# Dividing attention outputs by their softmax sums: 32x32 block transposes on VectorE in place of products on TensorE

## The chip, the core and the metric

One Trainium2 chip; the kernel is one program on one of its cores. The metric is the device time of one execution in microseconds (us); lower is better. The core has five engines that run side by side, each with its own queue in program order, tied by semaphores: TensorE (PE; PEld is its weight load), VectorE (DVE), ScalarE (ACT), GpSimd (POOL) and SyncE (SP). SBUF is the memory on the core; PSUM holds what TensorE writes.

## The reference, cut to what matters

The program is a network of two layers on 2048 tokens of width 256, with a context of 1601 rows. It has three attentions of 16 heads, with feed-forward and expert parts between them that the change does not touch.

```python
# first attention: queries from x, keys and values from the context
scores = jnp.einsum('bhqd,bhkd->bhqk', qh, kh) * scale
attn = jax.nn.softmax(scores, axis=-1)
out = jnp.einsum('bhqk,bhkd->bhqd', attn, vh)
...
# second attention (a1: y = x, causal) and third (a2: y = the context, not causal)
a = jax.nn.softmax(jnp.einsum('bhsd,bhtd->bhst', q, k) * D ** (-0.5), axis=-1)
if causal:
    s, t = (a.shape[-2], a.shape[-1])
    mask = (jnp.arange(t)[None, :] > jnp.arange(s)[:, None]).astype(a.dtype)
    a = a * mask
o = jnp.einsum('bhst,bhtd->bhsd', a, v)
```

In the second attention the mask comes after the softmax: the masked exponentials still count in the sum by which a row is divided.

## The kernel before, in words

Heads are taken in four groups of four (HG = 4), queries in four chunks of 512 (CH = 512, four blocks of 128, TPC = 4). An attention is thus a row of 16 chunks (n = 0 to 15), and each chunk runs over the key tiles of 128: 13 in the first and third attention, 16 in the second. The first attention (names that begin with `xa_`, function `attention`, about 60 to 722 us) and the other two (names with `a_`, function `attention_stacked`, the second from 1225 to 2248 us, the third from about 2400 to 3300) are written apart but work alike.

For one chunk and one key tile TensorE makes the scores of four heads (`sc`; "s" units, L851, L1372), ScalarE their exponentials (`e`, L693, L1218), TensorE the products with the values, summed over the key tiles in one PSUM tile (`po`, four heads in slots of 32 partitions; L887, L1395). The divisor is the sum of the exponentials. In the first attention it is one more row of the same product. In the other two it is a product with ones into `pd` (L1413, L1416), and GpSimd first adds key tiles together (`part_sum`, L1175, L1177), so that fewer products are needed. In the second attention the key tiles before the diagonal are "passed": they are masked out altogether, and only their sums are wanted; ScalarE leaves these in `span_sum` by the way (L1215), one column for each 128 queries and head, and no product with values follows.

Beside the scores of chunk n runs the preparation of chunk n + 1: products for the maximum of each row of scores (L864, L1338) go to PSUM buffers (two double ones `mx` in `attention`, three or, in the second attention, four `wb` in `attention_stacked`), and VectorE reduces each to a maximum (`part_max`, L757, L1266). TensorE must wait with the next such product until VectorE has freed a buffer, and everything behind that product in its queue waits too.

A finished chunk n - 1 is divided during chunk n. ScalarE copies `po` (and `pd`) to SBUF as `oc` (and `dc`; L743, L1187, L1189). Then, by units that also take one of the buffers `mx` or `wb`:

- "divisors": four fp32 products with columns of the identity (eight instructions in the trace, L939, L1345) turn the sums of 4 heads x 512 queries into a tile of 128 x 16; VectorE takes the reciprocal (L781, L1279). In the second attention a chunk with passed tiles first gets the total of `span_sum` (L1274) and adds it (L1276).
- First attention: "spread", a copy on ScalarE that repeats each inverse 32 times (L735); "divide", four products with the identity (L945) that bring the inverses back into the layout of `oc`.
- Second and third attention: "invert", a transpose by TensorE (L1348) and a copy by VectorE (L1282); "divide", four products with `pick_head`, a constant selector that GpSimd makes at the beginning (L1354).
- VectorE multiplies `oc` in SBUF by that tile in PSUM into `ot` (L800, L1286).

The order of all this is written out by hand. In `attention` each key tile of chunk n has a place in the list `lone`, and the three units of chunk n - 1 stand at places LEAD + 2 to LEAD + 4. In `attention_stacked` the list `work` holds the maxima of the next chunk, and the three units are put in at positions 24, 29 and 34; the list is then dealt out over the key tiles. Chunks 14 and 15 are divided after the last tile (the end of `order`, the list `after`). One list sets the order for every engine.

Of the kernel before, what the change touches and what calls it, by code (L numbers as in the profile page):

```python
# [357 lines left out]
def attention(nc, a, name, wq, wk, wv, wqs, wks, wvs, extra, xq, nkq, xk, nkk, nkeys, dk, causal, ot, ones, bq=None, bk=None, bv=None, ering=4, ones_at=None):  # L358
# [95 lines left out]
    for n in range(NC):  # L454
# [10 lines left out]
        if 0 < n < NC - 1:  # L465
            lone[LEAD + 2], lone[LEAD + 3], lone[LEAD + 4] = [(u, n - 1) for u in ("divisors", "spread", "divide")]
# [3 lines left out]
    for m in range(nkt * NC + 1):  # L470
# [25 lines left out]
    by_dve = ("pair", "divisors", "divide") + (("v",) if bv is not None else ())  # L496
# [9 lines left out]
    with ctx:  # L506
# [17 lines left out]
        inverse = sb("inverse", [P, TPC, HG])  # L524
        spread = sb("spread", [P, TPC, HG, SLOT])
# [15 lines left out]
        total_step, inverse_ready, inverse_spread, o_taken = sem("total_step"), sem("inverse_ready"), sem("inverse_spread"), sem("o_taken")  # L541
# [124 lines left out]
        def _(act):  # L666
            for u in order:
# [3 lines left out]
                if u[0] == "s":  # L671
# [12 lines left out]
                    if passed(n, kt):  # L684
                        if kt == 0 and n >= 2:


                            act.wait_ge(m_taken, m_at[("divisors", n - 2)] + 1)
# [41 lines left out]
                elif u[0] == "spread":  # L730
                    act.wait_ge(inverse_ready, u[1] + 1)
                    if u[1]:

                        act.wait_ge(m_ready, m_at[("divide", u[1] - 1)] + 1)
                    act.activation(spread[:, :, :, :], inverse[:, :, :].unsqueeze(3).to_broadcast([P, TPC, HG, SLOT]),  # L735
                                   ACT.Copy).then_inc(inverse_spread, 1)
# [12 lines left out]
        def _(dve):  # L749
            steps = 0  # L750
            for i, u in enumerate(order):
# [15 lines left out]
                elif u[0] == "divisors":  # L767
                    if u[1]:

                        dve.wait_ge(inverse_spread, u[1])  # L770
                    n, den = u[1], src[:, 0, :TPC * HG].rearrange("p (t j) -> p t j", j=HG)
                    if passed(n, 0):

                        dve.wait_ge(s_taken, s_at[("s", n, TPC * (n % NCH) - 1, HG - 1)] + 1)
                        dve.tensor_reduce(total[:, :, :], span_sum[:, n % 2, :, :, :n % NCH], AX.X, ALU.add).then_inc(total_step, 1)
                        dve.wait_ge(total_step, steps + 1)
                        dve.tensor_tensor(total[:, :, :], total[:, :, :], den, ALU.add).then_inc(total_step, 1)
                        dve.wait_ge(total_step, steps + 2)
                        steps += 2
                        den = total[:, :, :]  # L780
                    dve.reciprocal(inverse[:, :, :], den).then_inc(inverse_ready, 1)  # L781
                    dve.wait_ge(inverse_ready, n + 1)
                    dve.sem_inc(m_taken, 1)
# [13 lines left out]
                elif u[0] == "divide":  # L797
                    g, o = u[1] // NCH, CH * (u[1] % NCH)
                    dve.wait_ge(o_taken, NCOPY * u[1] + 1)
                    dve.tensor_tensor(ot[:, g, o:o + CH], oc[:, :], src[:, 0, :], ALU.mult).then_inc(m_taken, 1)  # L800

        @block.tensor
        def _(pe):
# [109 lines left out]
            for u in order:  # L913
# [20 lines left out]
                elif u[0] == "divisors":  # L934

                    pe.wait_ge(o_taken, NCOPY * (u[1] + 1))
                    pick = a["ident"][:, :].rearrange("p (j d) -> p j d", d=SLOT)[:, :, den_at]
                    for t in range(TPC):
                        last = pe.matmul(tile_of("m", u)[:, 0, HG * t:HG * t + HG], dc[:, P * t:P * t + P], pick, start=True, stop=True)  # L939
# [10 lines left out]
def attention_stacked(nc, a, name, wqs, wks, wvs, extra, xq, nkq, xk, nkk, nkeys, scale, causal, ot, ones, bq=None, bk=None, bv=None, ering=4, ones_at=None):  # L950
# [109 lines left out]
    with ctx:  # L1060
# [164 lines left out]
        def _(dve):  # L1225
# [74 lines left out]
            for u in order:  # L1300
                take(u)
# [1707 lines left out]
```

## Time and profile before

| what | value |
|---|---|
| three runs | 3876.47, 3884.2, 3910.75 us (median 3884.2) |
| profiled execution, its span | 3882.5 us |
| TensorE busy | 3392.2 us (87% of the span) |
| VectorE busy | 2480.8 us (64%) |
| ScalarE busy | 1950.3 us (50%) |
| GpSimd busy | 1423.1 us (37%) |

The profile describes one execution, and its span runs from the first to the last instruction; the times of the runs are taken around a whole execution. The execution with the profile has no time of its own beside its span, so the span stands against the median. Shares are means over stages with different limits. PEclk in the rows is the clock that TensorE was granted, as a share of full speed.

### The profile page before, as it was taken

The page shows a single profiled execution, that of the slowest core. Times are in us where ns is not written, and L with a number is a line of the kernel's source. Part 1 is how long each engine was busy: PE and PEld are TensorE (multiplying, and loading weights), DVE is VectorE, ACT ScalarE, POOL GpSimd, SP SyncE. Part 2 cuts the span into 40 slices and gives each one's busy share as a digit, 9 for nine tenths or more (in the row PEclk, how much of TensorE's full clock was granted, in tenths as well). Part 3 has the DMA queues.
Part 4 walks back from the last instruction along what each step waited for, and adds up shares of the span by engine and source line. Part 5 has one row for each costly group of instructions (what it writes and reads, how often), then busy time and mean ns, then how long its engine had stood idle before and what let it go on. Part 6 is the DMA issues. An engine that isn't in the chain of part 4 may idle for free. (4 is left out here: it accounts for less than half of the span.)

```text
span 3882.5 us, 65515 instructions
## 1 busy us (share of the span) xinstructions
PE 3392.2 (87%) x22711; PEld 1574.6 (41%) x22711; DVE 2480.8 (64%) x4757; ACT 1950.3 (50%) x3913; POOL 1423.1 (37%) x719
## 2 busy tenths in 40 slices
PE   5999999725994899999999986899999998969998
PEld 2333333414773233333332264233333232657776
DVE  5877687374114778777787355777777772555665
ACT  2777777421112257566666733255555555423443
POOL 2000000253222241434226140366666666505553
PEclk7999899866997799999999887799999999969999
DMA  1000000177772100100000030100000000437445
GB/s 58 11 15 10 13 6 6 66 271 257 229 241 91 33 13 9 25 6 17 17 9 5 1 107 23 39 14 17 14 15 14 8 9 1 130 112 258 93 83 116
DMA packets 163212, 239.02 MB, mean 62 GB/s; under 512 B 35859, under 2 KB 132826, under 8 KB 155994
## 3 DMA queue, kind: packets, MB, share of 16 engines
q1 hardware_dynamic: 142698, 209.40, 16.9%
q0 software_dynamic: 19056, 24.88, 3.5%
q8 instruction: 176, 2.88, 0.3%
q14 instruction: 130, 1.06, 0.1%
q10 hardware_dynamic: 1152, 0.79, 0.1%
HBM read 136.44 MB, written 68.92 MB: 53 GB/s over the span
## 5 line engine op out<-in xcount | busy, mean ns | idle before, releaser
L1266 DVE TENSOR_REDUCE a_part_max<-a_wb 128x1 f32<-128x512 f32 (+1 forms) x2048 | 1162.0, 625 | 232.3 <-PE a_wb L1338 221.7
L1218 ACT ACTIVATE a_e<-a_sc 128x512 f32<-128x512 f32 (+1 forms) x1472 | 795.2, 599 | 693.2 <-PE a_sc L1372 686.3
L1177 POOL TENSOR_TENSOR a_part_sum<-a_part_sum,a_e 128x2048 f32<-128x2048 f32 x160 | 724.6, 4528 | 103.3 <-ACT a_e L1218 87.1
L1338 PE MATMUL a_wb<-a_ks,a_qs 96*128 96x512 f16 (+1 forms) x2048 | 738.9, 372 | 26.5 <-DVEq L1246 9.5
L1372 PE MATMUL a_sc<-a_qs,a_ks 97*128 97x512 f16 (+1 forms) x1472 | 545.7, 384 | 11.7 <-DMA a_qs<-a_neg_max 8.1
L757 DVE TENSOR_REDUCE xa_part_max<-xa_mx 128x2 f32<-128x802 f32 x512 | 471.4, 986 | 128.1 <-PE xa_mx L864 125.4
L693 ACT ACTIVATE xa_e<-xa_sc 128x512 f32<-128x512 f32 (+1 forms) x832 | 445.6, 597 | 130.2 <-PE xa_sc L851 122.7
L1338 PEld LDWEIGHTS a_wb<-a_ks,a_qs 96*128 96x128 f16 x2048 | 200.6, 98 | 620.6 <-DVE a_part_max L1266 451.6
L1395 PE MATMUL a_po<-a_e,a_v 128*32 128x512 f32 (+1 forms) x2432 | 324.0, 605 | 1.9 <-ACT a_dc L1189 1.0
L1166 POOL TENSOR_TENSOR a_em<-a_e,a_later 128x512 f32<-128x512 f32 x64 | 80.9, 1265 | 579.1 <-issue 365.8
L887 PE MATMUL xa_po<-xa_e,xa_v 128*32 128x256 f32 (+1 forms) x3328 | 269.5, 396 | 7.5 <-ACT xa_oc L743 2.6
L1215 ACT ACTIVATE a_e<-a_sc 128x512 f32<-128x512 f32 x384 | 223.4, 646 | 29.4 <-PE a_sc L1369 28.5
L1372 PEld LDWEIGHTS a_sc<-a_qs,a_ks 97*128 97x128 f16 (+1 forms) x1472 | 145.5, 100 | 175.3 <-ACT a_e L1218 65.2
L864 PE MATMUL xa_mx<-xa_khi,xa_qhi 32*128 32x401 f16 x1024 | 180.1, 351 | 19.7 <-DVE xa_part_max L757 15.3
L1416 PE MATMUL a_pd<-a_e,ones 128*32 128x512 f32 (+1 forms) x1440 | 193.0, 608 | 0.0
L2607 POOL DMA_INDIRECT routed_sums<-moe_ye,moe_ids x79 | 140.1, 1773 | 141.2 <-DVE moe_ye L2750 136.7
L851 PE MATMUL xa_sc<-xa_qs,xa_ks 49*128 49x512 f16 (+1 forms) x832 | 176.7, 393 | 12.6 <-DMA xa_qs<-xa_neg_max 12.6
L2646 PE MATMUL moe_g<-wall,moe_xt 128*128 (+1 forms) x666 | 171.5, 315 | 1.0 <-ACT moe_xt L2698 0.8
L2646 PE MATMUL moe_up<-wall,moe_xt 128*128 (+1 forms) x666 | 169.8, 314 | 0.0
L635 POOL CAST xa_qhi<-xa_raw 128x512 f16<-128x512 f32 x16 | 9.8, 610 | 429.4 <-ACT xa_raw L705 421.7
L1369 PE MATMUL a_sc<-a_ks,a_qs 97*128 97x512 f16 x384 | 149.1, 407 | 8.8 <-ACT a_e L1215 7.1
L1175 POOL COPY a_part_sum<-a_e 128x2048 f32<-128x2048 f32 x28 | 52.9, 1890 | 278.2 <-ACT a_e L1218 270.7
(362 smaller groups left out, 4589.5 us busy)
## 6 DMA issues: line engine op xcount, KB each, us to landing
experts_w_up<-in_we SPq DMA_DIRECT2D x32, 1024.0 KB, 6.5
wall<-expert_halves SPq DMA_DIRECT2D x18, 1088.0 KB, 7.1
experts_w_down<-in_we SPq DMA_DIRECT2D x32, 512.0 KB, 6.0
a_qs<-a_stage SPq DMA_DIRECT2D x360, 32.0 KB, 1.9
moe_xr<-sorted_rows SPq DMA_DIRECT2D x79, 136.5 KB, 2.1
a_ks<-a_stage SPq DMA_DIRECT2D x336, 32.0 KB, 1.9
choose_whole<-in_wm SPq DMA_DIRECT2D x18, 544.0 KB, 9.0
expert_halves<-choose_cut SPq DMA_DIRECT2D x18, 544.0 KB, 8.3
```

Of the source, the lines that this page charges most:

```text
L693: act.activation(e[:r, m % ering, j, :], src[:r, :], ACT.Exp, scale=scale).then_inc(s_taken, 1)
L757: dve.tensor_reduce(part_max[:, 2 * h:2 * h + 2, t, c], src[:, :, :mxw], AX.X, ALU.max).then_inc(m_taken, 1)
L887: last = pe.matmul(po[h:h + SLOT, q], w, e[:r, m % ering, j, q], start=(kt == first and part == 0), stop=stop)
L1177: pool.tensor_tensor(part_sum[:, :, :], part_sum[:, :, :], tile, ALU.add).then_inc(pool_added, 1)
L1215: act.activation(e[:, m % ering, j, :], sc[(HG * m + j) % NSC][:, :], ACT.Exp, scale=scale, accum_out=span_sum[:, n % 2, t, j, c:c + 1]).t ...
L1218: act.activation(e[:r, m % ering, j, :], sc[(HG * m + j) % NSC][:r, :], ACT.Exp, scale=scale).then_inc(exp_done, 1)
L1266: dve.tensor_reduce(part_max[:, j, t, k:k + 1], src[:, :mxw], AX.X, ALU.max).then_inc(unit_taken, 1)
L1338: last = pe.matmul(dst[:, :mxw], qs[:STACK, j, n % NQ, P * t:P * t + P], ks[:STACK, g % 2, j, mxs[k]:mxs[k] + mxw], start=True, stop=True)
L1372: pe.matmul(sc[i % NSC][:r, :], ks[:STACK + 1, n // NCH % 2, j, P * kt:P * kt + r], qs[:STACK + 1, j, n % NQ, :], start=True, stop=True).t ...
L1395: last = pe.matmul(po[h:h + SLOT, :], w, e[:r, m % ering, j, :], start=(kt == first), stop=stop)
L1416: last = pe.matmul(pd[h:h + SLOT, :], ones[:r, :SLOT], e[:r, m % ering, j, :], start=(kt == first), stop=(kt == nkt - 1))
L2646: last = pe.matmul(dst[:, :], xt[j % 2][:, px, k, :], weights(u, pw, off + EI * k, EI), start=(k == 0 and px == 0 and pw == 0), stop=(k == ...
```

## The change

The division of a chunk becomes one unit "norm", on VectorE alone, with all operands in SBUF. VectorE transposes `dc` in blocks of 32x32 (`turned`), so that the sums stand in one column of each block; takes the reciprocal of these 128 x 16 values; transposes them back, each repeated 32 times, into the layout of `oc`; and multiplies. The units "divisors", "spread", "invert" and "divide" and the selector `pick_head` go. "norm" takes no buffer `mx` or `wb`. It stands where "divide" stood: at LEAD + 4 in `attention`, at position 34 in `attention_stacked`.

In the second attention a chunk with passed tiles has two more units: "total" at position 22 (VectorE sums `span_sum` and multiplies it by a small mask `in_block`) and "carry" at 28 (four small products on TensorE with `fold`, which sum over the parts of 32 queries into the layout of the turned sums; VectorE copies the result and later adds it). GpSimd makes `in_block`, VectorE `fold`, once. ScalarE's copies and passed exponentials now wait for the semaphores `divided` and `total_ready`.

The core of the diff (the helper `over` repeats along a new last axis):

```diff
@@ attention @@
-            lone[LEAD + 2], lone[LEAD + 3], lone[LEAD + 4] = [(u, n - 1) for u in ("divisors", "spread", "divide")]
+            lone[LEAD + 4] = ("norm", n - 1)
...
-    order += [("divisors", NC - 2), ("spread", NC - 2), ("divide", NC - 2), ("out", NC - 1),
-              ("divisors", NC - 1), ("spread", NC - 1), ("divide", NC - 1)]
+    order += [("norm", NC - 2), ("out", NC - 1), ("norm", NC - 1)]
...
-                        act.wait_ge(m_taken, m_at[("divide", n - 1)] + 1)
+                        act.wait_ge(divided, n)
                     act.activation(oc[:, :], po[:, :], ACT.Copy).then_inc(o_taken, 1)
...
-                elif u[0] == "divide":
-                    g, o = u[1] // NCH, CH * (u[1] % NCH)
-                    dve.wait_ge(o_taken, NCOPY * u[1] + 1)
-                    dve.tensor_tensor(ot[:, g, o:o + CH], oc[:, :], src[:, 0, :], ALU.mult).then_inc(m_taken, 1)
+                elif u[0] == "norm":
+                    n = u[1]
+                    g, o = n // NCH, CH * (n % NCH)
+                    dve.wait_ge(o_taken, NCOPY * (n + 1))
+                    dve.transpose(turned[:, :], dc[:, :]).then_inc(norm_step, 1)
+                    dve.wait_ge(norm_step, 3 * n + 1)
+                    dve.reciprocal(inverse[:, :], turned[:, :].rearrange("p (b r) -> p b r", r=SLOT)[:, :, den_at]).then_inc(norm_step, 1)
+                    dve.wait_ge(norm_step, 3 * n + 2)
+                    dve.transpose(turned[:, :].rearrange("p (b r) -> p b r", r=SLOT), over(inverse[:, :], SLOT)).then_inc(norm_step, 1)
+                    dve.wait_ge(norm_step, 3 * n + 3)
+                    dve.tensor_tensor(ot[:, g, o:o + CH], oc[:, :], turned[:, :], ALU.mult).then_inc(divided, 1)
...
@@ attention_stacked @@
-            work[24:24], work[29:29], work[34:34] = [("divisors", n - 1)], [("invert", n - 1)], [("divide", n - 1)]
+            work[34:34] = [("norm", n - 1)]
+            if passed(n - 1, 0):
+                work[22:22], work[28:28] = [("total", n - 1)], [("carry", n - 1)]
...
-    after = [(u, n) for n in (NC - 2, NC - 1) for u in ("divisors", "invert", "divide")]
+    after = [(u, n) for n in (NC - 2, NC - 1) for u in ("total", "carry", "norm") if u == "norm" or passed(n, 0)]
...
+                dve.tensor_reduce(total[:, :, :], span_sum[:, n % 2, :, :, :n % NCH], AX.X, ALU.add).then_inc(total_ready, 1)
...
+                dve.tensor_tensor(by_block[:, :, :, :],
...
+                elif u[0] == "carry":
                     dve.wait_ge(unit_ready, i + 1)
...
+                    dve.tensor_copy(divisor[:, :], src[:, :HG * TPC]).then_inc(unit_taken, 1)
...
+                    if n in carry_at:
+                        dve.wait_ge(unit_taken, number[("carry", n)] + 1)
+                        dve.tensor_tensor(divisor[:, :], divisor[:, :], den, ALU.add).then_inc(norm_step, 1)
...
+                elif u[0] == "carry":
+                    pe.wait_ge(fold_made, 1)
+                    pe.wait_ge(blocks_ready, carry_at[u[1]] + 1)
+                    for j in range(HG):
+                        last = pe.matmul(dst[SLOT * j:SLOT * j + SLOT, :HG * TPC], fold[:, :],
+                                         by_block[:, j, :, :].rearrange("p t u -> p (t u)"), start=True, stop=True)
```

## Rows read from the trace of the kernel before

**Rows 1.** Windows: stretch, length, busy us (instructions) by engine, PEclk, DMA share, GB/s.
```profile
214.00:252.00 38.00, 37.47 (x335) 12.80 (x333) 28.74 (x34) 28.89 (x56) 5.31 (x6) 1.00 0.05 12
1497.50:1533.50 36.00, 34.55 (x159) 10.74 (x159) 31.10 (x55) 30.34 (x98) 0.45 (x1) 1.00 0.05 12
2700.00:2750.00 50.00, 48.77 (x290) 15.46 (x292) 36.79 (x74) 28.52 (x54) 33.13 (x8) 1.00 0.10 22
```

**Rows 2.** Timeline, first attention: start us, length us, engine, line, operation, out<-in.
```profile
249.68 1.06 PE L939 MATMUL xa_mx<-ident,xa_oc 128*128 128x4 f32 x8
...
256.04 1.16 PE L945 MATMUL xa_mx<-ident,xa_spread 128*128 128x128 f32 x8
```

**Rows 3.** Timeline, third attention (TensorE, GpSimd), and GpSimd in the second (1579.35).
```profile
2701.79 1.06 PE L1345 MATMUL a_wb<-ident,a_dc 128*128 128x4 f32 x8
2702.71 0.38 PE L1372 MATMUL a_sc<-a_qs,a_ks 97*128 97x512 f16 x1
...
2704.28 9.20 POOL L1177 TENSOR_TENSOR a_part_sum<-a_part_sum,a_e 128x2048 f32<-128x2048 f32 x2 [2.83 <-ACT a_e L1218]
2704.40 0.28 PE L1348 MATMUL a_wb<-ident,a_inverse 128*16 128x128 f32 x1
2704.61 1.07 PE L1395 MATMUL a_po<-a_e,a_v 128*32 128x512 f32 x8
...
2707.27 1.15 PE L1354 MATMUL a_wb<-a_inverse_t,a_pick_head 16*128 16x128 f32 x8
2708.35 1.07 PE L1395 MATMUL a_po<-a_e,a_v 128*32 128x512 f32 x8
...
1579.35 32.58 POOL L1177 TENSOR_TENSOR a_part_sum<-a_part_sum,a_e 128x2048 f32<-128x2048 f32 x7 [3.10 <-ACT a_e L1218]
```

**Rows 4.** Timeline, the ends of the first, second and third attention.
```profile
709.50 1.05 PE L939 MATMUL xa_mx<-ident,xa_oc 128*128 128x4 f32 x8
...
720.34 0.69 DVE L800 TENSOR_TENSOR ot<-xa_oc,xa_mx 128x512 f32<-128x512 f32 x1 [2.89 <-PE xa_mx L945]
...
2234.73 1.06 PE L1345 MATMUL a_wb<-ident,a_dc 128*128 128x4 f32 x8
...
2247.10 0.69 DVE L1286 TENSOR_TENSOR a_ot<-a_oc,a_wb 128x512 f32<-128x512 f32 x1 [2.22 <-PE a_wb L1354]
...
3286.31 1.87 PE L1345 MATMUL a_wb<-ident,a_dc 128*128 128x4 f32 x8
...
3298.74 0.69 DVE L1286 TENSOR_TENSOR a_ot<-a_oc,a_wb 128x512 f32<-128x512 f32 x1 [2.22 <-PE a_wb L1354]
```

**Rows 5.** Timeline, VectorE and GpSimd between the attentions, 817 to 834 us.
```profile
817.60 11.49 POOL L1786 TENSOR_TENSOR router_cut<-router_whole,router_cut 128x1088 f16<-128x1088 f32 x5
822.29 2.50 DVE L1932 TENSOR_TENSOR router_pr<-router_pr,router_m 128x512 f32<-128x512 f32 x1
...
831.85 0.69 DVE L1946 TENSOR_TENSOR router_pr<-router_pr,router_mask 128x512 f32<-128x512 f32 x1
...
833.19 0.42 DVE L1948 TENSOR_SCALAR router_mask<-router_mask 128x512 f32<-128x512 f32 x1
```

**Rows 6.** Groups by line and shape: xcount | busy us, mean ns | idle before, releaser.
```profile
L1266 DVE TENSOR_REDUCE a_part_max<-a_wb 128x1 f32<-128x401 f32 x1024 | 520.9, 568 | 119.7 <-PE a_wb L1338 114.2
L757 DVE TENSOR_REDUCE xa_part_max<-xa_mx 128x2 f32<-128x802 f32 x512 | 471.4, 986 | 128.1 <-PE xa_mx L864 125.4
...
L743 ACT ACTIVATE xa_oc<-xa_po 128x512 f32<-128x512 f32 x16 | 9.6, 603 | 3.1 <-DVE ot L800 3.0
...
L1279 DVE RECIPROCAL a_inverse<-a_total 128x16 f32<-128x16 f32 x12 | 3.0, 253 | 0.4
```

**Rows 7.** Timeline at two gaps of TensorE, and a window of it (PEclk fourth).
```profile
444.75 0.92 PE L887 MATMUL xa_po<-xa_e,xa_v 128*32 128x256 f32 x8 [0.29 <-DVE xa_part_max L757]
...
448.00:452.00 4.00, 4.00 (x26) 0.50 0.05 7
...
3282.74 1.94 PE L1413 MATMUL a_pd<-a_part_sum,ones 128*32 128x512 f32 x8 [3.50 <-POOL a_part_sum L1177]
```

More of the change, by code:

```diff
@@ L489, in attention @@
             order.append(("out", n - 1))
-    order += [("divisors", NC - 2), ("spread", NC - 2), ("divide", NC - 2), ("out", NC - 1),
-              ("divisors", NC - 1), ("spread", NC - 1), ("divide", NC - 1)]
+    order += [("norm", NC - 2), ("out", NC - 1), ("norm", NC - 1)]
     by_act = ("k", "q", "s", "turn") + (("v",) if bv is None else ())
-    by_dve = ("pair", "divisors", "divide") + (("v",) if bv is not None else ())
+    by_dve = ("pair",) + (("v",) if bv is not None else ())
     s_at = {u: i for i, u in enumerate(u for u in order if u[0] in by_act)}
@@ L685, in _ @@
                         if kt == 0 and n >= 2:
-                            act.wait_ge(m_taken, m_at[("divisors", n - 2)] + 1)
+                            act.wait_ge(divided, n - 1)
                         c, t = kt // TPC, kt % TPC
@@ L749, in _ @@
         def _(dve):
-            steps = 0
             for i, u in enumerate(order):
@@ L1184, in copy_sums @@
                 if n:
-                    act.wait_ge(unit_taken, number[("divide", n - 1)] + 1)
+                    act.wait_ge(divided, n)
                 act.activation(oc[:, :], po[:, :], ACT.Copy).then_inc(o_taken, 1)
@@ new lines, in take @@
+                    dve.tensor_copy(divisor[:, :], src[:, :HG * TPC]).then_inc(unit_taken, 1)
+                elif u[0] == "norm":
+                    n = u[1]
+                    g, o = n // NCH, CH * (n % NCH)
+                    dve.wait_ge(o_taken, NCOPY * (n + 1))
+                    dve.transpose(turned[:, :], dc[:, :]).then_inc(norm_step, 1)
+                    steps = sum(4 if k in carry_at else 3 for k in range(n)) + 1
+                    dve.wait_ge(norm_step, steps)
+                    den = turned[:, :].rearrange("p (b r) -> p b r", r=SLOT)[:, :, 0]
+                    if n in carry_at:
+                        dve.wait_ge(unit_taken, number[("carry", n)] + 1)
+                        dve.tensor_tensor(divisor[:, :], divisor[:, :], den, ALU.add).then_inc(norm_step, 1)
+                        steps += 1
+                        dve.wait_ge(norm_step, steps)
+                        den = divisor[:, :]
+                    dve.reciprocal(inverse[:, :], den).then_inc(norm_step, 1)
+                    dve.wait_ge(norm_step, steps + 1)
+                    dve.transpose(turned[:, :].rearrange("p (b r) -> p b r", r=SLOT), over(inverse[:, :], SLOT)).then_inc(norm_step, 1)
+                    dve.wait_ge(norm_step, steps + 2)
+                    dve.tensor_tensor(ot[:, g, o:o + CH], oc[:, :], turned[:, :], ALU.mult).then_inc(divided, 1)
@@ L1298, in take @@
                     dve.sem_inc(unit_taken, 1)
+            if causal:
+                dve.tensor_reduce(fold[:, :], a["ident"][:, :].rearrange("p (b i) -> p i b", i=SLOT), AX.X, ALU.add).then_inc(fold_made, 1)
             for u in order:
-                take(u)
+                if u[0] == "total":
+                    carry_sums(u[1])
+                else:
+                    take(u)
         @block.tensor
```

126 lines of the change are left out of this document (39 added, 87 removed).

## The prediction

> **What bounds the kernel now.** I read the share of busy time by stretch first [rows 1], because the three attentions have different limits. In the stretch of the first attention TensorE is busy 37.47 of 38 us, VectorE 28.74, GpSimd 5.31. In the third, TensorE is busy 48.77 of 50, VectorE 36.79, GpSimd 33.13. So TensorE sets the pace there and VectorE follows at three quarters. In the middle of the second attention, where a chunk's key tiles are only summed and not multiplied by values, TensorE (34.55 of 36), VectorE (31.10) and ScalarE (30.34) take turns, and work taken off one is worth little. Next I read the order of time around one division in the first [rows 2] and the third attention [rows 3], because queues are in order: what matters is what stands behind a product on TensorE, and behind a wait on VectorE. Last come the three ends [rows 4], where nothing else runs and the whole division chain is on the path.
>
> **What the change takes off TensorE.** First attention: the eight "divisors" products hold it from 249.68 to about 250.67 (1.06 with the last one's drain, 0.07 of that overlapped), and the "divide" products from 256.04 for 1.08 in the same way [rows 2]: 2.07 us a chunk. Third: divisors 2701.79 to 2702.71 (0.92), turn 2704.40 to 2704.61 (0.21), divide 2707.27 to 2708.35 (1.08) [rows 3]: 2.21 a chunk. Fourteen of 16 chunks are divided inside the loop: 14 x 2.07 = 29.0 us and 14 x 2.21 = 30.9 us. Second attention: the same 2.21, but only in the seven inner chunks whose division falls among multiplied tiles (four with n%4 = 1, three with n%4 = 0); in the other seven it falls among summed tiles and I count nothing. There 7 x 2.21 = 15.5, less three carries of 0.6 us: 13.7 us. (A carry is eight products of 16 columns in four column groups; its dear end is the 0.92 of the divisors, its cheap end nothing.) Together 73.6 us. ScalarE's spread copy goes too; it is busy 28.89 of 38 us [rows 1], so I count nothing. GpSimd's selector constants and their successors, and the one fold reduction, lie before the loops, behind loads: nothing. No DMA is added or moved.
>
> **What it puts on VectorE.** A division becomes transpose, reciprocal, transpose, multiply in one unbroken piece, where before it was short pieces with maxima between. No row shows a VectorE transpose. The nearest are 128x512 instructions of one element at a time, 0.69 us [rows 5], and that is what I take; the cheap end is the 0.42 us of the SBUF-to-SBUF scalar instruction [rows 5], the dear end two passes, 1.38. The reciprocal of 128x16 takes 0.253 us [rows 6]. With 0.03 between dependent steps the block is 0.69 + 0.25 + 0.69 + 0.69 + 0.1 = 2.4 us (2.6 with the extra addition of a carry). VectorE has the time; but while it is in the block nobody empties the PSUM buffers of the maxima, and scores and value products stand behind the maxima in TensorE's queue.
> First attention, two buffers: TensorE stops at the third pair until the block and one pair (0.986 us [rows 6]) are done, 3.4 us; it would have issued that pair some 2.1 us on (512 pairs in 16 chunks [rows 6], so 32 in a chunk of 38 us, 1.2 us apart, the first already out). Stall 1.3 us a chunk, bounds 0.5 and 2.1: 14 x 1.3 = 18 us given back.
>
> **The collision with GpSimd.** The old multiplication read one operand from PSUM; the new one reads two from SBUF. What that costs beside GpSimd has a witness: the 128x512 multiplication at L1932 took 2.50 us while GpSimd ran five subtractions without a pause from 817.60 on, and the same kind of instruction at L1946 took 0.69 with GpSimd idle [rows 5]. The 1.81 us between them is the rest of a GpSimd instruction of about 2.3 us.
> The Trainium skill (SBUF — State Buffer, section Who interferes with whom) says that a VectorE instruction with two SBUF inputs and a GpSimd one that reads SBUF exclude each other, the later one waiting for the whole of the earlier. It speaks against this change, and the row agrees; without it the third attention would come out as in the first rival.
> In the third attention GpSimd adds key tiles 2 and 3 from 2704.28 for 9.20 us without a pause [rows 3]. VectorE comes to the new division where the old multiplication stood (just after 2708.42, when the divide's last product ended), 4.2 us after the first add began, less 1.3 for the turn and divide products no longer in front, plus about 1.2 for two maxima that the shorter list puts in front (0.568 each [rows 6]): about 4.1, at most 4.7. The multiplication is ready 1.7 later, at 5.8 to 6.4, when the second add (4.6 to 9.2) has just begun. It waits some 3.2 us, and the block is 1.7 + 3.2 + 0.7 = 5.6 us. With three buffers TensorE gets three maxima with their scores out (some 0.4 us apart, 1.3 us) and in half of the chunks a value product of 1.0 us; then it waits for the block and one maximum: 5.6 + 0.57 - 1.8 = 4.4, say 4.3 us a chunk: 14 x 4.3 = 60 us. Bounds: 0.4 if the multiplication goes straight through, 5.8 if it meets the beginning of an add.
> Second attention: in the four inner chunks with n%4 = 1 GpSimd has only the short masks of the diagonal at that place, stall 0.5 each, 2 us. In the three with n%4 = 0 its seven adds without a pause begin at 1579.35 [rows 3], where the division falls; there both the carry's addition and the multiplication read two SBUF operands and can each meet one: some 2.3 + 3.3 us of wait, a block of 8, a stall of 6 each, 18 us. Together 20 (bounds 2 and 30).
>
> **The ends.** First attention: from 709.50 to 720.34 + 0.69 = 721.03, 11.5 us [rows 4]. After the change chunk 14 is divided in VectorE's idle time during chunk 15, and what is left is a copy on ScalarE (0.6 [rows 6]) and the block (2.4) with 0.3 of hand-over: 3.3, a gain of 8.2. Third: 3286.31 to 3299.43, 13.1; left are two such copies (1.2), the block and the hand-overs, 3.9: a gain of 9.2. Second: 2234.73 to 2247.79, 13.1; but there the carries of chunks 14 and 15 stand behind the last tile on TensorE, and the copy of chunk 15 waits for the division of chunk 14: 0.9 + 2.6 + the longer of copies and carry (1.9) + 2.6 + hand-overs, 8.5: a gain of 4.5. Together 22 us.
>
> **The clock.** A stall lasts long enough to matter for TensorE's clock. After 3.50 us without work at 3282.74 the first products ran at half their former pace [rows 7], and in the first attention the granted clock was 0.50 (1.2 of 2.4 GHz) through 448 to 452 us, some 3 us after a gap of only 0.29 us at 444.75 [rows 7]. So some of the 17 long stalls (14 + 3) will lower it. I take half of them at 1.5 us each, a few microseconds at the lower level: 13 us; the cheap end is nothing, the dear end is the second rival.
>
> **The sum.** -73.6 - 22 + 18 + 60 + 20 + 13 = +15.4 on the span of 3882.5: 3898. Around the span lies 1.7 us as the median of the runs (3884.2) has it, so 3900 us, 0.4% over the median. The runs shown spread from 3876 to 3911, so I call a difference under 1% (39 us) no change that can be told here.
>
> **The rivals.**
> First, the block does not meet GpSimd, because the multiplication comes between two adds or the two engines do not exclude each other here. For it: in the first attention, with GpSimd busy 5.31 of 38 us, nothing is met. Against it: L1932, and a position fixed by the order from chunk to chunk. Then the third attention stalls 14 x 0.8 = 11, the second 4, and the clock holds: -73.6 - 22 + 18 + 11 + 4 = -63, 3821 us.
> The Trainium skill's page VectorE: DVE Perf Modes (section Rules for kernel authors) recommends VectorE as the fastest place for 32x32 transposes. It prices the instruction alone; it would have this rival win, and no row here shows the instruction.
> Second, on the slow side: the stalls of about 4.3 us in the third attention lower the clock in nearly every chunk, as the 3.50 us at its end did. It decides from a length of stall that lies somewhere between the 0.29 us behind which the clock fell by itself and the 3.50 us behind which the first products were slow [rows 7]. The price of one is 5 us (some 13 us at 0.50 at the ratio of eight such products' 1.07 us [rows 3] and 1.94 us [rows 7] would lose some 6): 17 x 5 = 85 in place of 13: 3972 us.
> Third, the change does not bring what it says because TensorE is not the pace even in the first and third attention: its busy time counts drains, and VectorE's maxima run back to back in bursts. Then half of the 59.9 us is lost (or the transposes take two passes, which costs 14 x 1.38 in the first and about 10 us in the second attention, and nothing in the third, where it is hidden in the wait): 3930 us.
>
> **How the numbers follow.** Forecast 0.55, with a range of its own from 3860 to 3945; first rival 0.15; second 0.20; third 0.10. Range for 8 in 10: 3840 to 3970; below lie most of the first rival, above the dear half of the second. Faster by over 1%: 0.13, the first rival; slower by over 1% (over 3923): the second rival, most of the third and the top of the forecast, 0.31; between: 0.56.
>
> **What would show it.** In the trace after: no divisors, turn or divide products; transposes of about 0.69 us; multiplications of about 0.69 in the first attention but of 3 to 5 us in the third, each ending when a GpSimd add ends; behind them TensorE idle for 3 to 5 us before a maximum, released by VectorE; the ends 8, 4 and 9 us shorter. I am wrong if the third attention's multiplications last 0.69, if TensorE's idle time behind the block is under 1 us, or if the granted clock there is much below 1.

## The result, and the profile after

The changed kernel takes 3941.1 us in the median of 4 runs (3932.4 to 3950.4), the kernel before 3880.3 (4 runs beside them); the ratio is 1.0145, 95% interval 1.0112 to 1.0178. That is slower by more than the 1% that was set as the bound, inside the range of 3840 to 3970 and 41 us above the predicted 3900. The profiled execution has a span of 3940.2 us against 3882.5: +57.7.

First the division's own instructions, in the groups by line and shape of the changed kernel (count | busy us, mean ns | idle before), and the group of the products for the maxima, whose idle time is TensorE's wait, after (L1335) and before (L1338):

```profile
L1276 DVE TENSOR_TENSOR a_ot<-a_oc,a_turned 128x512 f32<-128x512 f32 x32 | 71.8, 2244 | 1.1
L1274 DVE STREAM_TRANSPOSE a_turned<-a_inverse 128x512 f32<-128x512 f32 x32 | 22.8, 711 | 1.1
L1262 DVE STREAM_TRANSPOSE a_turned<-a_dc 128x512 f32<-128x512 f32 x32 | 22.4, 701 | 50.9 <-ACT a_dc L1160 50.9
L781 DVE TENSOR_TENSOR ot<-xa_oc,xa_turned 128x512 f32<-128x512 f32 x16 | 11.1, 692 | 0.6
...
L1335 PE MATMUL a_wb<-a_ks,a_qs 96*128 96x512 f16 (+1 forms) x2048 | 762.8, 383 | 120.0 <-DVE a_part_max L1254 101.0 <-DVEq L1234 9.8 <-DMA a_qs<-a_stage 6.1
...
L1338 PE MATMUL a_wb<-a_ks,a_qs 96*128 96x512 f16 (+1 forms) x2048 | 738.9, 372 | 26.5 <-DVEq L1246 9.5 <-DVE a_part_max L1266 8.3 <-DMA a_qs<-a_stage 6.0
```

A transpose takes 0.70 or 0.71 us, as taken. The multiplication takes 0.69 in the first attention and 2.24 in the mean of the other two. TensorE's idle time before the products for the maxima was 26.5 us and is 120.0; 101.0 of that ended when VectorE finished a maximum (8.3 before).

Where the 57.7 us lie is read from the timeline, at the last multiplication of each attention (for before [rows 4]) and the first maxima of the second and third. In the changed kernel:

```profile
690.57 0.69 DVE L781 TENSOR_TENSOR ot<-xa_oc,xa_turned 128x512 f32<-128x512 f32 x1
...
1242.12 4.27 DVE L1254 TENSOR_REDUCE a_part_max<-a_wb 128x1 f32<-128x512 f32 x7 [1.36 <-PE a_wb L1335]
...
2255.11 0.69 DVE L1276 TENSOR_TENSOR a_ot<-a_oc,a_turned 128x512 f32<-128x512 f32 x1
...
2446.32 3.95 DVE L1254 TENSOR_REDUCE a_part_max<-a_wb 128x1 f32<-128x401 f32 x8 [5.93 <-PE a_wb L1335]
...
3355.50 0.69 DVE L1276 TENSOR_TENSOR a_ot<-a_oc,a_turned 128x512 f32<-128x512 f32 x1
```

and the same two first maxima before:

```profile
1262.47 3.68 DVE L1266 TENSOR_REDUCE a_part_max<-a_wb 128x1 f32<-128x512 f32 x6 [1.50 <-PE a_wb L1338]
...
2438.51 3.95 DVE L1266 TENSOR_REDUCE a_part_max<-a_wb 128x1 f32<-128x401 f32 x8 [5.84 <-PE a_wb L1338]
```

| stage | before, us | after, us | difference | forecast (clock apart) |
|---|---|---|---|---|
| to the end of the first attention | 721.0 | 691.3 | -29.8 | -19.2 |
| to the second's first maxima | 541.4 | 550.9 | +9.4 | 0 |
| second attention | 985.3 | 1013.7 | +28.4 | +1.8 |
| to the third's first maxima | 190.7 | 190.5 | -0.2 | 0 |
| third attention | 860.9 | 909.9 | +49.0 | +19.9 |
| rest | 583.1 | 584.0 | +0.9 | 0 |

The forecast column is the prediction's own terms; its 13 us for the clock belong to the second and third attention. The +9.4 lies in router and expert work that the change doesn't touch; in the kernels below, which leave that stretch alone too, it takes 535 to 554 us, so 9 us is within its chance.

The windows say what kind of time it is. Each covers 14 chunks of the first, second and third attention, from ScalarE's copy of chunk 0 to that of chunk 14 (stretch, length, busy us and count by engine, PEclk, DMA share, GB/s). Before:

```profile
126.00:682.00 556.00, 547.28 (x4904) 191.26 (x4902) 426.92 (x494) 416.44 (x791) 34.50 (x42) 0.98 0.04 10
1387.00:2190.00 803.00, 765.67 (x4557) 258.84 (x4554) 617.02 (x1029) 518.63 (x1260) 277.26 (x108) 1.00 0.05 12
2541.00:3243.00 702.00, 687.22 (x4136) 221.10 (x4135) 506.68 (x1006) 404.88 (x756) 470.23 (x112) 1.00 0.05 12
```

After:

```profile
126.00:661.00 535.00, 525.32 (x4680) 162.49 (x4678) 443.79 (x522) 411.32 (x778) 34.48 (x42) 0.96 0.04 10
1366.00:2205.00 839.00, 767.69 (x4402) 239.51 (x4402) 661.49 (x1066) 518.68 (x1261) 277.16 (x108) 0.96 0.05 11
2549.00:3310.00 761.00, 687.27 (x3904) 199.08 (x3900) 562.67 (x1020) 405.62 (x757) 470.10 (x112) 0.95 0.05 11
```

In the third attention TensorE has some 230 instructions fewer, yet is busy as long as before: what the products gave (30.9 us by the forecast) the lower clock (0.95 in place of 1.00) took back. Its idle time went from 14.8 to 73.7 us: +58.9, where the stalls were put at 60. In the first, idle time rose by 1.0, not by 18. In the second it rose by 34.0, not by 20, and the clock fell too.

One chunk of the third attention in the timeline:

```profile
2669.76 9.20 POOL L1148 TENSOR_TENSOR a_part_sum<-a_part_sum,a_e 128x2048 f32<-128x2048 f32 x2 [2.00 <-ACT a_e L1190]
...
2674.54 0.70 DVE L1262 STREAM_TRANSPOSE a_turned<-a_dc 128x512 f32<-128x512 f32 x1
...
2675.57 0.71 DVE L1274 STREAM_TRANSPOSE a_turned<-a_inverse 128x512 f32<-128x512 f32 x1
2676.31 3.19 DVE L1276 TENSOR_TENSOR a_ot<-a_oc,a_turned 128x512 f32<-128x512 f32 x1
...
2680.05 0.34 PE L1335 MATMUL a_wb<-a_ks,a_qs 96*128 96x401 f16 x1 [3.57 <-DVE a_part_max L1254]
...
2681.68 1.94 PE L1404 MATMUL a_pd<-a_e,ones 128*32 128x512 f32 x8
```

The multiplication begins beside the second of GpSimd's two additions (the first line holds both), ends at 2679.50, 0.54 us after it (2678.96), and so did most of its 0.69 us of work behind it. Meanwhile no maximum is taken, TensorE stands for 3.57 us, and soon after, eight products take 1.94 us, where eight of that shape take 1.07 at full clock [rows 3, 7]. The 13 other inner chunks are alike: multiplications of 2.4 to 4.0 us, gaps of 3.1 to 4.9.

In the second attention, at a division among summed tiles (the first four lines) and at one whose carry's addition and multiplication both meet additions (the others):

```profile
1446.43 0.71 DVE L1274 STREAM_TRANSPOSE a_turned<-a_inverse 128x512 f32<-128x512 f32 x1
...
1447.18 0.69 DVE L1276 TENSOR_TENSOR a_ot<-a_oc,a_turned 128x512 f32<-128x512 f32 x1
...
1448.53 0.61 PE L1335 MATMUL a_wb<-a_ks,a_qs 96*128 96x512 f16 x1 [1.35 <-DVE a_part_max L1254]
...
1560.64 9.15 POOL L1148 TENSOR_TENSOR a_part_sum<-a_part_sum,a_e 128x2048 f32<-128x2048 f32 x2 [2.29 <-ACT a_e L1190]
...
1561.80 3.40 DVE L1268 TENSOR_TENSOR a_divisor<-a_divisor,a_turned 128x16 f32<-128x16 f32 x1
...
1566.27 4.07 DVE L1276 TENSOR_TENSOR a_ot<-a_oc,a_turned 128x512 f32<-128x512 f32 x1
...
1571.00 0.61 PE L1335 MATMUL a_wb<-a_ks,a_qs 96*128 96x512 f16 x1 [7.90 <-DVE a_part_max L1254]
```

An addition of 16 columns takes 3.40 us, because it waits as the multiplication does. At the summed tiles VectorE waits for nothing, the block is 2.7 us long and TensorE's gap only 1.35; but the window behind it shows the granted clock at about half for 10 us:

```profile
1438.00:1448.00 10.00, 8.44 (x36) 2.07 (x36) 9.12 (x18) 10.00 (x36) 0.00 (x0) 1.00 0.09 22
1448.00:1458.00 10.00, 9.44 (x33) 2.48 (x33) 8.20 (x13) 4.55 (x8) 2.21 (x2) 0.52 0.00 1
```

### The profile page after: what moved, and what is told of

Read it like the earlier page. It is cut to its first block and busy times, and to the rows that moved or that the text cites. A ratio compares the mean times of both kernels' runs of the same rounds, so it can differ in the third digit from the quotient of the medians.

```text
span 3940.2 us, 64014 instructions
## 1 busy us (share of the span) xinstructions
PE 3361.1 (85%) x22007; PEld 1491.6 (38%) x22007; DVE 2602.9 (66%) x4846; ACT 1943.1 (49%) x3897; POOL 1420.3 (36%) x716
## 5 line engine op out<-in xcount | busy, mean ns | idle before, releaser
L1335 PE MATMUL a_wb<-a_ks,a_qs 96*128 96x512 f16 (+1 forms) x2048 | 762.8, 383 | 120.0 <-DVE a_part_max L1254 101.0
L1360 PE MATMUL a_sc<-a_qs,a_ks 97*128 97x512 f16 (+1 forms) x1472 | 559.4, 395 | 11.9 <-DMA a_qs<-a_neg_max 8.0
L1335 PEld LDWEIGHTS a_wb<-a_ks,a_qs 96*128 96x128 f16 x2048 | 203.2, 99 | 752.0 <-DVE a_part_max L1254 558.8
L1383 PE MATMUL a_po<-a_e,a_v 128*32 128x512 f32 (+1 forms) x2432 | 334.3, 622 | 2.3 <-ACT a_dc L1160 1.2
L1404 PE MATMUL a_pd<-a_e,ones 128*32 128x512 f32 (+1 forms) x1440 | 203.4, 638 | 0.0
```

The lines of the kernel that those rows point to most:

```text
L1335: last = pe.matmul(dst[:, :mxw], qs[:STACK, j, n % NQ, P * t:P * t + P], ks[:STACK, g % 2, j, mxs[k]:mxs[k] + mxw], start=True, stop=True)
L1360: pe.matmul(sc[i % NSC][:r, :], ks[:STACK + 1, n // NCH % 2, j, P * kt:P * kt + r], qs[:STACK + 1, j, n % NQ, :], start=True, stop=True).t ...
L1383: last = pe.matmul(po[h:h + SLOT, :], w, e[:r, m % ering, j, :], start=(kt == first), stop=stop)
L1404: last = pe.matmul(pd[h:h + SLOT, :], ones[:r, :SLOT], e[:r, m % ering, j, :], start=(kt == first), stop=(kt == nkt - 1))
```

## The experiments

Ratios are against runs of the kernel before on the same chip, whose medians were 3880 to 3887 us. The theory to test: the loss is the wait of VectorE's instructions with two operands in SBUF for a GpSimd addition; the wait makes the block long, TensorE stands, the clock falls. The rivals: the unbroken block is enough by itself; GpSimd slows VectorE in another way; TensorE isn't the pace.

**The first attention alone.** `attention` as changed, `attention_stacked` as before.

> The change in the first attention alone; the second and third divide as before. Theory (the loss is the multiplication that waits for GpSimd in the other two): the first attention ends near 691 us instead of 721, as in the changed kernel, and the rest is as before: a span of 3882.5 - 30 = 3853 us. If the stretch between the first and the second attention really got 9 us longer through the change and not by chance, 3862. Rival (the parts are coupled: work pulled forward in one stage is lost in the next): above 3870.

Measured: 3857.6 us (8 runs), ratio 0.993 (0.9898 to 0.9963). The windows of the second and third attention are those of before (804 and 702 us), and the stretch between first and second took 544 us. The parts don't touch each other: the change gains in the first attention and loses in the other two. (The median lies between the theory's two values; the rival's, above 3870, is out.)

**The third attention's division early.** Only the place changes.

```diff
-            work[34:34] = [("norm", n - 1)]
+            at = 34 if causal else 20
+            work[at:at] = [("norm", n - 1)]
```

> The changed kernel with the division of the third attention at position 20 of the list in place of 34, that is right behind ScalarE's two copies and before GpSimd's first copy and additions. Nothing else changes. Theory (the wait for a GpSimd addition makes the block long, the long stall lowers the clock): the multiplication takes 0.69 us, the block 2.5, TensorE's gap about 1 us, the clock holds, and the third attention gets some 78 us shorter than in the changed kernel (from +49 to -29 against before): 3862 us. Rival (the unbroken block of 2.5 us is enough to lower the clock, wait or no wait): the gap is 1 to 2 us, the clock still falls in most chunks, 3890 us. Second rival (TensorE is not the pace, so products taken off it are worth nothing): not under 3890 even with the clock held.

Measured: 3862.7 us (8 runs), ratio 0.9932 (0.9897 to 0.9966). Its window of the third attention:

```profile
2540.00:3224.00 684.00, 660.17 (x3900) 193.14 (x3898) 521.99 (x1020) 404.96 (x757) 470.54 (x112) 1.00 0.05 12
```

77 us shorter than after the change: 50 of idle time (23.8 left) and 27 of busy time, for the clock holds at 1.00. The same instructions in another place gain 18 us against the kernel before, though the second attention's loss is still in it; TensorE is the pace.

**Early in the second too.**

```diff
-            work[34:34] = [("norm", n - 1)]
+            work[20:20] = [("norm", n - 1)]
             if passed(n - 1, 0):
-                work[22:22], work[28:28] = [("total", n - 1)], [("carry", n - 1)]
+                work[8:8], work[14:14] = [("total", n - 1)], [("carry", n - 1)]
```

> As the run before, and in the second attention too the division stands at position 20 (the total of the passed sums at 8, the carry at 14). Theory: the blocks of 9 us in that attention become 2.7, their gaps of 7.9 us about 1, and the second attention gets 40 us shorter than in the changed kernel: 3822 us. Rival (the short gaps of 1.36 us there, which also were followed by a lower clock, are enough, and there are more of them now): 3850 us.

Measured: 3842.7 us (4 runs), ratio 0.9884 (0.9825 to 0.9942). The theory missed, the rival was near. The window of the second attention:

```profile
1370.00:2192.00 822.00, 768.92 (x4402) 241.44 (x4400) 645.90 (x1066) 520.42 (x1261) 277.30 (x108) 0.96 0.05 11
```

No block meets an addition there any more (2.5 to 2.7 us each), and still the clock is at 0.96: ten of the fourteen leave gaps of 1.8 to 2.3 us, and behind each of the ten the granted clock fell. In this attention the unbroken block alone is enough.

**GpSimd's additions in quarters**, the division at its place:

```diff
-                            pool.tensor_tensor(part_sum[:, :, :], part_sum[:, :, :], tile, ALU.add).then_inc(pool_added, 1)
+                            for j in range(HG):
+                                last = pool.tensor_tensor(part_sum[:, j, :], part_sum[:, j, :], tile[:, j, :], ALU.add)
+                            last.then_inc(pool_added, 1)
```

> The changed kernel with each of GpSimd's additions of 128x2048 cut into four of 128x512, in the second and third attention; the division stays where it is. Theory (VectorE's instruction with two operands in SBUF waits for the whole of the GpSimd instruction that runs): a wait is now at most one quarter, some 1.2 us, the multiplications take 0.7 to 1.9 us, TensorE's gaps fall from 4.6 to about 2, and the time falls by two thirds of what the move to position 20 brings: 3860 us. Rival (GpSimd slows VectorE as long as it runs at all, by sharing and not by exclusion): multiplications still of about 3 us, 3940 us. If the cut makes GpSimd's additions much dearer, it falls behind and the time rises beyond 3940.

Measured: 3861.7 us (8 runs), ratio 0.9952 (0.9921 to 0.9984). The multiplication's line (shortest, median and longest in ns), GpSimd's, and the window of the third attention:

```profile
L1278 DVE TENSOR_TENSOR a_ot<-a_oc,a_turned x32: 691/818/1611, 1378.2 to 3278.4; 128x512 f32<-128x512 f32 x32
```

```profile
L1149 POOL TENSOR_TENSOR a_part_sum<-a_part_sum,a_e x640: 1252/1269/1769, 1316.3 to 3270.5; 128x512 f32<-128x512 f32 x160
```

```profile
2515.00:3229.00 714.00, 671.07 (x3902) 196.54 (x3898) 529.45 (x1020) 404.29 (x756) 518.15 (x406) 0.98 0.05 12
```

The longest multiplication falls from 4.07 to 1.61 us: one quarter (1.27) at most. It is the whole instruction that is waited for, not GpSimd's work as such. Four quarters cost GpSimd 5.1 us in place of 4.5, and some wait in their turn (1.77): each of the 17 that took over 1.7 us began while a multiplication was still running.

**GpSimd's additions left out.** A copy and the semaphore stay, so the sums lack those tiles.

```diff
-                            pool.tensor_tensor(part_sum[:, :, :], part_sum[:, :, :], tile, ALU.add).then_inc(pool_added, 1)
+                            pool.sem_inc(pool_added, 1)
```

> The changed kernel, division at position 34 as it stands, but GpSimd's additions in the second and third attention are left out (its copy stays, so the sums lack those key tiles). Theory (without a GpSimd addition there is nothing to wait for): the multiplications take 0.69 us, the blocks 2.5, TensorE's gaps in the third attention fall from 4.6 to about 1.5 us, and the clock falls seldom: 3860 us, as with the additions cut in four (3861.7). Rival (position 34 is bad by itself, whatever GpSimd does): gaps of 3 us and more, 3900 us.

Measured: 3841.5 us (2 runs), ratio 0.9893 (0.983 to 0.9956), faster than the theory's 3860. Multiplication, second and third attention:

```profile
L1276 DVE TENSOR_TENSOR a_ot<-a_oc,a_turned x32: 691/692/821, 1397.7 to 3268.6; 128x512 f32<-128x512 f32 x32
```

```profile
1378.00:2193.00 815.00, 762.57 (x4406) 239.12 (x4403) 639.70 (x1066) 519.29 (x1261) 91.65 (x67) 0.97 0.05 12
2537.00:3229.00 692.00, 657.37 (x3902) 194.95 (x3898) 521.53 (x1020) 403.48 (x756) 26.51 (x14) 1.00 0.05 12
```

In the third attention a block at position 34 that meets no addition costs (34.6 - 14.8) / 14 = 1.4 us of idle time a chunk, and the clock holds. Against the changed kernel it gives the price of the wait: 39 us of idle time, and 687.27 - 657.37 = 29.9 us of busy time from the clock, 2.1 us a chunk. The second attention is still 12 us longer than before (815 against 803), with no addition to meet: there the block itself costs.

**One operand in PSUM.** The turn back goes to a buffer `wb`, which "norm" takes in turn with the maxima.

```diff
-                    dve.transpose(turned[:, :].rearrange("p (b r) -> p b r", r=SLOT), over(inverse[:, :], SLOT)).then_inc(norm_step, 1)
+                    dve.transpose(src[:, :].rearrange("p (b r) -> p b r", r=SLOT), over(inverse[:, :], SLOT)).then_inc(norm_step, 1)
...
-                    dve.tensor_tensor(ot[:, g, o:o + CH], oc[:, :], turned[:, :], ALU.mult).then_inc(divided, 1)
+                    dve.tensor_tensor(ot[:, g, o:o + CH], oc[:, :], src[:, :], ALU.mult).then_inc(divided, 1)
```

> The changed kernel, the unbroken division at position 34, GpSimd's additions whole; only the place of one operand is changed in the second and third attention: the turn back writes into a PSUM buffer wb (taken in turn with the maxima), and the multiplication reads one operand from there, as the old one did. Theory (it is the two operands in SBUF that make it wait): the multiplications take 0.69 us in all chunks though GpSimd adds beside them, blocks 2.5, gaps in the third attention near 1.6 to 2.0 us (one buffer fewer for the maxima), the three blocks of 9 us in the second shrink only in part, to about 6, since the carry's addition still reads two operands in SBUF: 3865 us. Rival (any VectorE instruction that touches SBUF waits): multiplications still of 3 to 4 us, 3940 us.

Measured: 3878.1 us (8 runs), ratio 0.9995 (0.9963 to 1.0027). The multiplication's line, one carry's addition in the second attention, and the windows of the second and third:

```profile
L1276 DVE TENSOR_TENSOR a_ot<-a_oc,a_wb x32: 686/686/689, 1381.8 to 3290.9; 128x512 f32<-128x512 f32 x32
```

```profile
1559.87 3.40 DVE L1268 TENSOR_TENSOR a_divisor<-a_divisor,a_turned 128x16 f32<-128x16 f32 x1
...
1362.00:2197.00 835.00, 772.13 (x4406) 240.48 (x4403) 653.31 (x1066) 519.94 (x1261) 277.25 (x108) 0.96 0.05 11
2542.00:3246.00 704.00, 664.90 (x3898) 195.66 (x3897) 524.23 (x1020) 404.43 (x756) 470.25 (x112) 0.99 0.05 12
```

In all 14 inner chunks of the third attention a whole addition runs beside the multiplication, and none takes over 689 ns; the carry's addition, whose two operands stay in SBUF, still takes 3.40 us. That settles the mechanism of the wait. The third attention gets 57 us shorter by it (704 against 761). The time is 13 us over the theory's: the second attention stays at 835 us at a clock of 0.96.

**The division in three pieces**, early, with two maxima between them, in the second and third attention.

```diff
+            work[16:16], work[19:19], work[22:22] = [("norm_turn", n - 1)], [("norm_back", n - 1)], [("norm", n - 1)]
             if passed(n - 1, 0):
+                work[6:6], work[12:12] = [("total", n - 1)], [("carry", n - 1)]
```

> In the second and third attention the division is early (as at position 20) and cut into three pieces with two maxima between one and the next: the turn at position 16, (addition,) reciprocal and turn back at 19, multiplication at 22; total at 6 and carry at 12. Theory (in the second attention the unbroken block of 2.7 us alone starves TensorE, since among tiles that are only summed it has nothing else queued, and the gaps of 1.9 to 2.3 us lower the clock): no piece is longer than 1.2 us, the gaps fall under 0.5 us, the clock holds, the second attention gets about 25 us shorter than with the whole block at position 20 (3842.7), the third stays: 3818 us. Rival (the clock in the second attention falls for another reason, such as less work for TensorE in general): 3840 us, with the same spells of low clock.

Measured: 3813.2 us (4 runs), ratio 0.9825 (0.9784 to 0.9865). Second and third attention, and the multiplication's line:

```profile
1352.00:2150.00 798.00, 752.64 (x4403) 237.02 (x4399) 636.90 (x1065) 519.30 (x1260) 277.44 (x108) 0.99 0.05 12
2495.00:3174.00 679.00, 661.31 (x3898) 191.63 (x3896) 527.52 (x1020) 404.25 (x756) 470.20 (x112) 1.00 0.05 12
...
L1282 DVE TENSOR_TENSOR a_ot<-a_oc,a_turned x32: 670/692/1442, 1361.6 to 3220.3; 128x512 f32<-128x512 f32 x32
```

The second attention's stretch is 24 us shorter than with the whole block early and 41 shorter than after the change, the clock nearly holds, and VectorE does the same work. It is the unbroken stretch in which VectorE takes no maximum that costs. The place isn't free of GpSimd: in the third attention the 14 multiplications inside the loop take 1.22 to 1.44 us, because each begins beside GpSimd's plain copy of a key tile (1.89 us, `a_part_sum<-a_e`). With waits that short the clock there still holds at 1.00.

**The old division kept in the second attention**, the third early, the first as changed.

> The first attention as changed, the third with the division at position 20, the second with the old division by TensorE. Theory (the second attention is where the transposes lose): second attention as before the change, third 29 us shorter, first 30 shorter: 3880 - 59 = 3822 us. Rival (what the second attention lost in the run with both early is chance of the clock): no better than that run, 3840 us.

Measured: 3824.9 us (4 runs), ratio 0.985 (0.981 to 0.989), as the theory had it. Its second attention takes 804 us, as before the change; with pieces it took 798. So most of the gain comes from the first and the third.

**Pieces in the first attention too**, at the places of the three old units.

```diff
-            lone[LEAD + 4] = ("norm", n - 1)
+            lone[LEAD + 2], lone[LEAD + 3], lone[LEAD + 4] = [(u, n - 1) for u in ("norm_turn", "norm_back", "norm")]
```

> As the run with three pieces (3813 us), and the first attention's division in three pieces too, at places LEAD + 2 to LEAD + 4, where the three old units stood. Theory (there the block was covered by the four query products that follow it, except in chunk 14, where there are none and the gap of 1.39 us lowered the clock, 9.5 us for that chunk): that gap goes, the other chunks stay as they are, 3805 us. Rival (the fall there comes anyway, as others in that attention come without a gap): 3813 us.

Measured: 3823.8 us (4 runs), ratio 0.9834 (0.9767 to 0.99): no gain over the run before with pieces. First and second attention in the profiled execution, the slowest of the four:

```profile
134.00:690.00 556.00, 536.77 (x4680) 163.88 (x4678) 440.65 (x522) 411.12 (x778) 34.49 (x42) 0.94 0.04 10
1391.00:2185.00 794.00, 748.41 (x4404) 235.13 (x4401) 635.99 (x1065) 518.91 (x1261) 277.43 (x108) 1.00 0.05 12
```

The gap in chunk 14 is gone, but the first attention's idle time is 19.2 us, where the whole blocks left 9.7: in 11 chunks TensorE now has a gap of some 0.55 us, and outside the spells of low clock nearly every chunk takes 1.3 us more. Except in chunk 14, pieces are worse here than a whole block. Why a whole block costs nothing in most chunks of this attention is in the changed kernel's timeline: right behind it come query products (L800), which need no buffer of the maxima. In chunk 14, the second half of these lines, there are none:

```profile
296.51 0.69 DVE L781 TENSOR_TENSOR ot<-xa_oc,xa_turned 128x512 f32<-128x512 f32 x1
296.71 1.98 PE L800 MATMUL xa_sc<-xt,wq 128*128 128x512 f32 x4
298.62 0.34 PE L845 MATMUL xa_mx<-xa_khi,xa_qhi 32*128 32x401 f16 x2
...
630.36 0.69 DVE L781 TENSOR_TENSOR ot<-xa_oc,xa_turned 128x512 f32<-128x512 f32 x1
...
632.01 0.34 PE L845 MATMUL xa_mx<-xa_khi,xa_qhi 32*128 32x401 f16 x2 [1.39 <-DVE xa_part_max L748]
```

**Only that one division in pieces** in the first attention.

> As the run with three pieces in the second and third attention (3813 us); in the first attention the division stays whole where query products follow it, and only that of chunk 13, which has none behind it, is cut into the three pieces. Theory (a whole block is right under the cover of the four query products, pieces are right without it): chunk 14 of the first attention takes 33.9 us in place of 41.9 and the other chunks stay at 35.8 to 39.6: 3805 us. Rival (spells of low clock come in the first attention about as often, whatever is done): the chunk is mended and another one of about 9 us comes elsewhere, 3813 us.

Measured: 3808.7 us (4 runs), ratio 0.9809 (0.9757 to 0.9862). ScalarE's copies of chunks 13 and 14, first of the changed kernel, then of this one:

```profile
618.78 0.60 ACT L735 ACTIVATE xa_oc<-xa_po 128x512 f32<-128x512 f32 x1
660.67 0.61 ACT L735 ACTIVATE xa_oc<-xa_po 128x512 f32<-128x512 f32 x1
```

```profile
644.63 0.60 ACT L739 ACTIVATE xa_oc<-xa_po 128x512 f32<-128x512 f32 x1
678.51 0.60 ACT L739 ACTIVATE xa_oc<-xa_po 128x512 f32<-128x512 f32 x1
```

Chunk 14 takes 33.9 us in place of 41.9, as the theory had it. But the 14 chunks together take 544 us against 535: three others ran 8 us longer at the lower clock, with no such gap ahead, where the changed kernel had one. So the rival holds for the sum, and against 3813.2 no difference can be told.

## Why the prediction came out as it did

**What bounds the kernel**: right for the third attention, where a run can show it: with the clock held, TensorE's busy time without the products is 29.9 us less (687.22 to 657.37 in the run without additions), against 30.9 forecast, and with the division early the window gets 18 us shorter than before (684 against 702).

**The first attention**: TensorE's busy time fell by 22.0 us (547.28 to 525.32), where the products were put at 29.0. The granted clock fell as well, from 0.98 to 0.96; by an estimate from these two shares (0.04 of 535 us less 0.02 of 556) some 10 us more went to the lower clock, enough to cover the other 7. The stall of "1.3 us a chunk" failed: idle time rose by 1.0 us in all. The step counted what TensorE could issue until the third pair and left out the query products that stand behind the division, 2 us of work that needs no free buffer. Only chunk 14, without them, showed the gap (1.39).

**The collision with GpSimd**: right, and nearly in size. Multiplications of 2.4 to 4.0 us were forecast at 3.9 (3.2 of wait), idle time +60, measured +58.9. The Trainium skill (SBUF — State Buffer, section Who interferes with whom) has the rule on which this step leaned, and adds that a VectorE instruction with at most one SBUF input, outside the modes that use both ports, does not contend with GpSimd; the runs agree on both sides (686 to 689 ns with one operand in PSUM, up to 4.07 us with two in SBUF). The first rival fell here. The Trainium skill's page VectorE: DVE Perf Modes (section Rules for kernel authors) calls VectorE the fastest place for a 32x32 transpose; no run here times one elsewhere, and the instruction's 0.70 us was not what decided.

**The second attention**: here a step failed. "In the other seven it falls among summed tiles and I count nothing": what a product taken off TensorE is worth there no run separates, but the block put on VectorE is not free. Each of the seven left a gap of 1.35 us or more (one 1.84), and behind it the clock went to half for up to 10 us. The carry's wait was seen and sized too low: 6 us of stall forecast, 7.6 to 7.9 measured. Idle time rose by 34.0 where 20 was put; three gaps of 7.8 and seven of 1.4 make 33 of it. (The second attention has three buffers `wb`, like the third, and not four as the description of the kernel before says.)

**The clock**: the step that missed most, by its size. "I take half of them at 1.5 us each", 13 us in all. In the third attention alone the lower clock took 29.9 us, 2.1 in every chunk: each stall was followed by it, as the second rival said, at less than half of that rival's price of 5 us. That price took 13 us at half clock for each stall, a length that none of its rows shows; the window's clock (0.95 over 761 us, so some 76 us at half) makes it some 5 us in each of the 14 chunks. In the second attention the busy time shows some 19 us more (767.69 against 748.41 in the run with pieces everywhere, whose window of 794 us had a clock of 1.00).

**The ends**: nearly right. From the end of the windows above to the last multiplication: first 39 to 30 us, second 58 to 51, third 56 to 46, so gains of about 9, 7 and 10 against 8.2, 4.5 and 9.2.

So the sum was short by 42 us: the first attention 10.6 better than its terms, the third 29 and the second 27 worse than theirs, less the 13 set aside for the clock, and some 9 of chance between the attentions. The outcome lies between forecast and second rival. That the sum came within 42 us is luck in part: 17 us of stall in the first attention that never came stood against the clock's price, which was far too low. And the outcome that the prediction held most likely, no difference over 1% (0.56), didn't come; slower by over 1% had 0.31.

## What to carry to other kernels

Moving work from the engine that sets the pace to one with time to spare is right only if the pieces fit between what the pacing engine waits for: the same division was 1.5% slower in one unbroken block at a place where GpSimd adds, 1.2% faster than before in one block at an earlier place in both, and 1.8% faster in three pieces there (each with the first attention as changed). Pieces aren't right everywhere: in the first attention query products that need no buffer stand behind the block, and the whole block cost TensorE less than the pieces did. Before an operand moves from PSUM to SBUF, look at what GpSimd runs at that moment, and at the length of one of its instructions. And a stall of TensorE is to be priced with the spell of lower clock behind it: in the third attention 2.1 us on top of some 4.

## What was not expected of the hardware

The length of a gap alone doesn't tell whether the clock falls behind it. In the third attention it fell behind all 14 gaps of 3.1 to 4.9 us (the changed kernel), nine of 14 of 1.5 to 2.1 us (additions in quarters), four of 14 of 1.3 to 1.9 us (one operand in PSUM) and none of 14 of 1.1 to 1.6 us (no additions). In the second, all seven gaps of 1.35 to 1.84 us among tiles that are only summed were followed by half clock, and in the run with pieces two of three gaps of 0.71 us. So the second rival's condition, a length of stall that decides, isn't borne out. The wait goes both ways: with the additions in quarters, some of GpSimd's took 1.77 us in place of 1.27. Spells at the lower clock also come in the first attention without a gap of that size, in other chunks from kernel to kernel; what sets them off stays open.
